# Reordering the work ahead of the first head in a transformer layer on one core

### What is the reference?

```python
mod = (silu(c) @ wmod)                          # sa, ca, ga, sb, cb, gb
h = layernorm(x) * (1 + ca) + sa                # x: 2048 x 128
qkv = einsum('bsd,dhf->bshf', h, w_qkv) + b_qkv # 16 heads, 3 x 64
q, k = rope(q), rope(k)
scores = q @ k.T / sqrt(192) + alibi            # per head, causal
attn = softmax(scores) @ v
x = x + ga * (einsum('bshd,hdm->bsm', attn, w_out) + b_out)
```

### What does the change do?

Loads are ordered by when they are first used, with a semaphore for each group, and the output weights are loaded near the end of the heads and scaled in the last slot. The norm, its square root, the turning and the split run in blocks of 512 tokens. Head 0 is projected and rotated ahead of the values and among their first tiles, and its operands are placed from value tiles 4 and 8 on. Its maxima are taken three banks a tile from tile 6 on. The projected blocks of heads 1 and 2 are copied out of PSUM by ScalarE (`take`) and rotated by GpSimd (`rotate`). Slot -1 is gone. Within the heads, the places of one projection, of some sums and of high and low parts move, and GpSimd gets two more strips a head from VectorE (`LOW_PAIRS`). The constant credit on all semaphores is taken out. The diff is cut to its core.

```diff
-PROJ_AT = [13, 14, 15, 16]
+PROJ_AT = [11, 14, 15, 17]
...
-SUM_AT = PROJ_AT
-HIGH_AT = [NPAIR + p for p in (2, 5, 7, 11)]
-LOW_AT = [NPAIR + p for p in (3, 6, 8, 12)]
+SUM_AT = [13, 14, 15, 17]
+HIGH_AT = [NPAIR + p for p in (2, 5, 7, 8)]
+LOW_AT = [NPAIR + p for p in (5, 6, 8, 12)]
...
-FIRST_PROJ_AT = [[1, 3, 5, 7], [8, 10, 12, 14]]
-LOW_PAIRS = (0, 1, 3, 8, 14, 15, 16, 17)
+FIRST = [e for e in range(len(RING)) if RING[e][0] == "max"]
+MAX_FROM, MAX_PER = 6, 3
+FIRST_PROJ_AT = {(0, 2): 0, (0, 3): 1, (1, 0): 3, (1, 1): 5, (1, 2): 7, (1, 3): 9, (2, 0): 11, (2, 1): 13, (2, 2): 15, (2, 3): 16}
+FIRST_HIGH_AT = {(0, 0): 0, (0, 1): 1, (0, 2): 2, (0, 3): 3, (1, 0): 7, (1, 1): 9, (1, 2): 11, (1, 3): 13}
+FIRST_ROPE_AT = {(0, 2): -1, (0, 3): 0}
+FIRST_LOW_AT = {(0, 0): 0, (0, 1): 1, (0, 2): 2, (0, 3): 3}
+PLACE_HIGH_AT, PLACE_LOW_AT = 4, 8
+STEPS = NT + 2
+def firsts(step):
+    n = (step - MAX_FROM) * MAX_PER
+    return FIRST[n:n + MAX_PER if step < STEPS - 1 else None] if step >= MAX_FROM else []
+def at_step(at, step):
+    return [of for of, n in at.items() if n == step]
+LOW_PAIRS = (0, 3, 8, 14, 16, 17)
 LOW_BY = [int(j % 2 == 0 or j // 2 not in LOW_PAIRS) for j in range(NS)]
+OUTPUT_AT = [6, 8, 11]
...
+        condition_loads = [(ccol[:, 0:1], c_col), (w_mod, wmod)]
+        bias_loads = [(bqk_sb[dst, :], bqk[src, 0, :]) for dst, src in HALVES]
+        table_loads = [*((cs[dst, 0, :], cossin[src, 0, :]) for dst, src in HALVES),
                        *((cs[dst, 1, :], cossin[src, 1, :]) for dst, src in OTHER_HALVES)]
+        late_loads = [(bvc[:], bv), (brow[:, 0, :], bout), (wg_sb[:], wg), (bg_sb[:, 0:1], bg),
+                      (b1_sb[:], b1), (b2_sb[:], b2)]
...
+            first_stats(0)
+            first_stats(1)
+            first_mean(0)
...
+            first_mean(1)
+            first_scale(0)
+            first_stats(2)
+            first_stats(3)
+            first_mean(2)
+            first_mean(3)
+            first_scale(1)
...
+                    wait(dve, s_rope, 3 * ROPES)
...
+            first = Head(0, 0)
+            first_low(0)
+            dve.wait_ge(s_bd, 1)
+            link(dve.tensor_reduce(vscale[:, 0:1], psV[:].rearrange("p a b -> p (a b)"), AX.X, ALU.max))
+            link(dve.tensor_scalar(vscale[:, 1:2], vscale[:, 0:1], 1e-30, 2.0 ** -15, ALU.max, ALU.mult))
+            link(dve.reciprocal(vscale[:, 2:3], vscale[:, 1:2]), "scale")
+            dve.wait_ge(s_ld_tab, 16 * (len(bias_loads) + len(table_loads)))
+            rope(first, 0, psB[:, 2, :])
+            first_low(1)
+            rope(first, 1, psB[:, 3, :])
+            first_low(2)
+            first_low(3)
+            dve.wait_ge(s_set, POOL_MAXIMA)
+            for step in range(-1, STEPS):
+                k = step % VR
+                if 0 <= step < NT:
+                    dve.wait_ge(s_vcopy_a, step + 1)
+                    if step >= VR:
+                        dve.wait_ge(s_vst[k], 32 * (step // VR))
+                    dve.scalar_tensor_tensor(prob_lo[:, 2 * k:2 * k + 2, :], psM if step % 2 else psS,
                                              vscale[:, 2:3], prob_hi[:, 2 * k:2 * k + 2, :], ALU.mult,
                                              ALU.subtract).then_inc(s_vcopy_v, 1)
-                for g in range(2):
-                    if t - 1 in FIRST_PROJ_AT[g]:
-                        b = FIRST_PROJ_AT[g].index(t - 1)
-                        rope(Head(0, g), b, psJ[:, b % 2, :])
-                    if t - 4 in FIRST_PROJ_AT[g]:
-                        low_block(Head(0, g), FIRST_PROJ_AT[g].index(t - 4))
+                for g, b in at_step(FIRST_ROPE_AT, step):
+                    rope(first, b, psB[:, b - 2, :])
+                for g, b in at_step(FIRST_LOW_AT, step):
+                    low_block(first.plus(g), b)
+                for e in firsts(step):
+                    reduce_bank(first, e)
+            maxima(first)
...
+            def take(g, b):
+                i = NB * (g - 1) + b
+                bias = bqk_sb[:, g:g + 1]
+                act.wait_ge(s_proj, NB * g + b + 1)
+                if i >= 2:
+                    act.wait_ge(s_rope, ROPES + 3 * (i - 2) + 3)
+                act.activation(taken[i % 2][0], psB[:, 0, :], ACT.Identity, bias=bias)
+                for dst, src in ((slice(0, DH), slice(DH, P)), (slice(DH, P), slice(0, DH))):
+                    act.activation(taken[i % 2][1][dst, :], psB[src, 0, :], ACT.Identity,
+                                   bias=bias[src, :]).then_inc(s_raw, 1)
...
+            def rotate(g, b):
+                t = slice(b * TB, (b + 1) * TB)
+                i = NB * (g - 1) + b
+                full, exchanged = taken[i % 2]
+                pool.wait_ge(s_raw, 2 * (i + 1))
+                pool.wait_ge(s_lo, NB * (g - 1) + b + 1)
+                pool.tensor_tensor(qk[:, t], full, cs[:, 0, t], ALU.mult).then_inc(s_rope, 1)
+                pool.tensor_tensor(rope_sin[:, b % 2, :], exchanged, cs[:, 1, t], ALU.mult).then_inc(s_rope, 2)
+                pool.wait_ge(s_rope, ROPES * g + 3 * b + 3)
+                pool.tensor_tensor(qk[:, t], qk[:, t], rope_sin[:, b % 2, :], ALU.subtract).then_inc(s_qk, 1)
+            def second_low(b):
+                t = slice(b * TB, (b + 1) * TB)
+                pool.wait_ge(s_hi, NB + b + 1)
+                pool.tensor_tensor(qk_parts[1][:, 1, t], qk[:, t], qk_parts[1][:, 0, t],
+                                   ALU.subtract).then_inc(s_lo, 1)
...
+            pool.wait_ge(s_ld_ext, 16)
+            pool.tensor_copy(Ql[:, 1, :], stage[:, T:2 * T]).then_inc(s_alibi, 1)
+            pool.memset(mxp[:], -3.0e38).then_inc(s_set, 1)
+            for b in range(NB):
+                sum_block(first, b)
+            projection_weights_low(first.plus(1))
+            for b in range(NB):
+                rotate(1, b)
+                if b == 1:
+                    projection_weights_low(first.plus(2))
+                if b:
+                    second_low(b - 1)
+            second_low(NB - 1)
+            for b in range(NB):
+                rotate(2, b)
...
+            first = Head(0, 0)
+            bound_values()
+            for b in range(2):
+                pe.wait_ge(s_v0, mark["hTl", b])
+                project(first, b, psB[:, 2 + b, :])
+            pe.wait_ge(s_wvh, 1)
+            pe.wait_ge(s_wvl, 1)
+            pe.wait_ge(s_v0, mark["scale"])
+            for step in range(STEPS):
+                if step < NT:
+                    if step >= 2:
+                        pe.wait_ge(s_vcopy_a, step - 1)
+                        pe.wait_ge(s_vcopy_v, step - 1)
+                    else:
+                        pe.wait_ge(s_mod, 4 * (step + 1))
+                    pe.wait_ge(s_v0, mark["hTl", step // TPB])
+                    tt = slice(step * P, (step + 1) * P)
+                    for c in range(2):
+                        cc = slice(c * TB, (c + 1) * TB)
+                        o = (psM if step % 2 else psS)[:, c, :]
+                        pe.matmul(o, hTh[:, tt], wv_hi[:, cc], start=True, stop=False)
+                        pe.matmul(o, hTh[:, tt], wv_lo[:, cc], start=False, stop=False)
+                        mm = pe.matmul(o, hTl[:, tt], wv_hi[:, cc], start=False, stop=True)
+                    mm.then_inc(s_vproj, 1)
+                for g, b in at_step(FIRST_PROJ_AT, step):
+                    if g == 0:
+                        pe.wait_ge(s_v0, mark["hTl", b])
+                        project(first, b, psB[:, b - 2, :])
+                    else:
+                        i = NB * (g - 1) + b
+                        if i:
+                            pe.wait_ge(s_raw, 2 * i)
+                        else:
+                            pe.wait_ge(s_rope, 3 * 2 + 3)
+                        project(first.plus(g), b, psB[:, 0, :])
+                for e in firsts(step):
+                    n, before = ring_before(e, False, False)
+                    if before:
+                        pe.wait_ge(s_rope, ROPES)
+                    else:
+                        pe.wait_ge(s_red, RING[n][1] + 1)
+                    if e == FIRST[0]:
+                        pe.wait_ge(s_set, POOL_MASKS)
+                    max_bank(first, e)
+            turn = RING.index(("turn", 0))
+            pe.wait_ge(s_red, NM)
+            turn_maxima(first, turn)
             pe.wait_ge(s_vcopy_a, NT)
             pe.wait_ge(s_vcopy_v, NT)
-            pe.wait_ge(s_v0, mark["brow"])
+            for p in range(SCORE_LEAD):
+                score(first, p)
+            pe.wait_ge(s_raw, 4 * NB)
...
+            sp.dma_start(stage[:, T:2 * T], ext.rearrange("h s r t -> (h s r) t")).then_inc(s_ld_ext, 16)
+            load_weights(first.plus(1))
+            for dst, src in late_loads:
+                sp.dma_start(dst, src).then_inc(s_ld, 16)
+            load_weights(first.plus(2))
             sp.wait_ge(s_alibi, 1)
```

(116 more changed lines are left out.)

277 lines of the change are left out of this document (144 added, 133 removed).

### Where does the old version spend its time?

How to read it: one execution, slowest core, us unless ns; L and a number is a source line. 1 busy time by engine, 2 the same in 40 slices (tenths; PEclk the granted TensorE clock), 3 DMA queues, 4 the chain that set the end, 5 groups by cost and what they waited for, 6 DMA issues and landing times. The chain is left out here.

```text
span 1158.8 us, 26414 instructions
## 1 busy us (share of the span) xinstructions
PE 1023.0 (88%) x10372; PEld 808.9 (70%) x10372; DVE 928.8 (80%) x1624; ACT 768.6 (66%) x964; POOL 673.9 (58%) x544
## 2 busy tenths in 40 slices
PE   1374899999999999999999999998996888999997
PEld 1152577777778787787787787777874756777775
DVE  4677779999999999999999999976832565888887
ACT  1143057777778678777787787767685466877775
POOL 0012068888889788888898888878689510000000
PEclk9988579999999999999999999979998898999999
DMA  7035662661843815527437256172621652043100
GB/s 207 36 146 173 104 132 44 110 132 25 149 90 63 152 39 115 129 25 150 88 66 152 48 106 132 28 142 61 162 93 48 245 115 49 2 82 50 33 10 10
DMA packets 134143, 108.45 MB, mean 94 GB/s; under 512 B 113241, under 2 KB 115810, under 8 KB 126978
## 3 DMA queue, kind: packets, MB, share of 16 engines
q1 hardware_dynamic: 134018, 106.75, 42.4%
HBM read 37.33 MB, written 18.94 MB: 49 GB/s over the span
## 5 line engine op out<-in xcount | busy, mean ns | idle before, releaser
L401 POOL TENSOR_TENSOR prob_lo<-prob,prob_hi 128x512 f16<-128x512 f32 (+1 forms) x448 | 530.0, 1208 | 82.6 <-ACT prob L774 79.8
L773 ACT ACTIVATE prob_hi<-psA 128x1024 f16<-128x1024 f32 (+1 forms) x288 | 281.8, 979 | 200.9 <-DVE prob_lo L401 88.2
L548 DVE TENSOR_REDUCE mxp<-psB 128x1 f32<-128x512 f32 (+3 forms) x640 | 348.3, 600 | 54.4 <-PE psB L964 38.4
L774 ACT ACTIVATE prob<-psA 128x1024 f32<-128x1024 f32 (+1 forms) x288 | 280.9, 975 | 0.0
L987 PE MATMUL psA<-Qx,Kx 69*128 69x512 f32 (+3 forms) x640 | 244.1, 386 | 26.5 <-ACT prob L774 26.3
L1017 PE MATMUL psB<-v,prob_hi 128*128 128x65 f16 x2176 | 235.1, 195 | 1.4 <-POOL prob_lo L401 1.4
L1017 PEld LDWEIGHTS psB<-v,prob_hi 128*128 128x128 f16 x2176 | 202.7, 97 | 46.2 <-issue 27.7
L1019 PE MATMUL psB<-v,prob_hi 128*128 128x64 f16 x2176 | 234.0, 196 | 0.0
L1021 PE MATMUL psB<-v,prob_lo 128*128 128x65 f16 x2176 | 232.5, 193 | 0.0
L990 PE MATMUL psA<-Ql,Kl 128*128 128x512 f32 (+3 forms) x640 | 232.2, 373 | 0.0
L959 PE MATMUL psB<-Kx,Qx 68*128 68x512 f32 (+3 forms) x640 | 208.7, 428 | 20.3 <-DMA Qx<-qk_parts 20.0
(11 more groups left out here) (179 smaller groups left out, 1384.2 us busy)
## 6 DMA issues: line engine op xcount, KB each, us to landing
Kl<-qk_parts SPq DMA_DIRECT2D x64, 256.0 KB, 6.2
Ql<-qk_parts SPq DMA_DIRECT2D x64, 256.0 KB, 6.2
Kx<-qk_parts SPq DMA_DIRECT2D x32, 256.0 KB
Qx<-qk_parts SPq DMA_DIRECT2D x32, 256.0 KB
v<-v_scratch SPq DMA_DIRECT2D x32, 256.0 KB, 6.2
att_scratch<-att SPq DMA_DIRECT2D x16, 512.0 KB, 6.8
v_scratch<-prob_hi SPq DMA_DIRECT2D x16, 256.0 KB, 2.1
v_scratch<-prob_lo SPq DMA_DIRECT2D x16, 256.0 KB, 2.3
```

The source lines that it names most:

```text
L401: engine.tensor_tensor(strip(prob_lo, h, j), prob[:, j % 4, c0:c1], strip(prob_hi, h, j), ALU.subtract).then_inc(s_pl[LOW_BY[j]], 1)
L548: red = dve.tensor_reduce(mxp[:, qt, k0 // TB:k0 // TB + 1], ring(k)[:, col:col + w], AX.X, ALU.max)
L773: act.activation(prob_hi[:, 2 * n:2 * n + 2, :].rearrange("p a b -> p (a b)")[:, c0:c1], scores, ACT.Exp)
L774: act.activation(prob[:, 2 * (p % 2):2 * (p % 2) + 2, :].rearrange("p a b -> p (a b)")[:, c0:c1], scores, ACT.Exp).then_inc(s_exp, 1)
```

### How fast was the old version?

| what | value |
|---|---|
| time, median of three runs | 1156.05 us (1155.32 to 1165.06) |
| the profiled execution's own time | 1160.57 us |
| its span | 1158.8 us |
| TensorE busy | 1023.0 us, 88% |
| VectorE busy | 928.8 us, 80% |
| ScalarE busy | 768.6 us, 66% |
| GpSimd busy | 673.9 us, 58% |
| mean granted TensorE clock | 0.95 of full speed |

### Faster or slower?

The edit saved 2.7% of the run time.

The changed kernel took 1126.16 us (median of four runs, 1123.19 to 1130.09) against 1155.68 us for the kernel before: a ratio of 0.9732, 95% interval 0.9669 to 0.9794. It is about 30 us faster, where 52 were forecast. A second set of runs of the unaltered changed kernel gave 0.9688 (0.9594 to 0.9781). The two profiled executions differ by more than the medians, 1160.57 to 1124.81 us, spans 1158.8 to 1123.0 us.

What follows compares the result with a forecast made beforehand. VectorE was taken to set the pace until the first head is attended, with TensorE nearly full from there. The first score 52 us earlier and nothing counted for the heads gave 1156 - 52 = 1104 us, range 1088 to 1121.

Steps and rivals of the forecast that it cites:

- The setup: Ahead of the first value matmul: loads by need and the norm in blocks start it at about 33 us, saving 27.
- Head 0's maxima among the value tiles: First value matmul to last maximum: VectorE's work of 50 us, with some stalls on placing, makes the stretch 54 us.
- From the last maximum to the first score: Before the first head: 8 us until the maxima's row and the values are loaded, first score at about 95 us.
- What the interleaving is worth: Values before the first head: head 0's maxima run between the value tiles, within a 54 us stretch.
- the rotations on GpSimd: Ahead of the heads: GpSimd's rotations of heads 1 and 2 run beside values and maxima, ending near 90 us.
- The heads: Sixteen heads: GpSimd has room for two more strips of 1.25 us a head, so neither gain nor loss.

### Why was the prediction right in direction and wrong in size?

The change made the kernel about 30 us faster (1155.68 to 1126.16 us). The cause is mainly the setup ahead of the first head: the first value matmul moved from 60.25 to 31.09 us, and that is 29 of the 37 us by which the first score came earlier. About 16 of these 29 us are one wait that the loads by need took away: with the norm's first square root made to wait for the tables and the alibi rows again, the first value matmul came at 47.4 us and the kernel took 1147.09 us, where the changed kernel took 1131.05 in the same set of runs.

The forecast was 1104 us, and the measured time is 22 us more. Of these, 15 were missing at the first score, which came 37 us earlier and not 52, and 2 more at the first weighted strip, 34.6 us earlier (156.5 to 121.9). The rest, some 5 us, is within what the runs of one kernel differ by: the profiled spans lie 35.8 us apart, the medians 29.5.

- **The setup.** The prediction put the first value matmul at about 33 us, a saving of 27. It was 31.09, a saving of 29. Right, and the loads by need are shown to carry 16 of them; the norm in blocks and the output weights, the other reasons that it gave, were not undone one by one.
- **Head 0's maxima among the value tiles.** This is the step that failed. The prediction took VectorE's work of 50 us, added 4 of stalls, and had the stretch last 54 us. The work was well sized (52.8 us), but the stretch took 67.5 us, since VectorE idled 14.7 us in it. I had taken the busiest engine's work for the length of a stretch in which all engines and one DMA queue take their work in order and wait for each other. The maxima need head 0's placed rows, which took from 50.2 to 59.3 us to be issued and land, and with TensorE standing 4.7 us for them the next value tiles stood too: about 6 us of VectorE's idle time lie right there. Some 7 more it stood in short waits for ScalarE's high parts of the values. Trying to step round the wait for the rows made it worse: with the maxima two tiles later and four a tile, TensorE waited 12.6 us for the three banks to be reduced, and the last maximum came at 106.8 us instead of 98.6. A later start alone was not tried.
- **From the last maximum to the first score.** The prediction allowed 8 us for the row of maxima and the values together; the measured gap was 11.7 us, so this term was too small as well. The row was ready at 99.7 us but sat in the queue behind stores and loads that the first score doesn't need. With the row sent first, the first score came at 103.3 us and the first weighted strip at 114.8 instead of 121.9. The total does not show it for certain: with the heads' old constants added the kernel took 1113.58 us against 1118.82 with those constants alone, a difference within the noise.
- **What the interleaving is worth.** With all of head 0's maxima after the value tiles, the last maximum came 10 us later but the first score only 0.6 to 2 us later, and the kernel took 1129.62 us, no different from the changed one. So of the 25 us that the prediction gave to this part, 8 came, counted to the first score (36.9 less 29.2), and they are not the interleaving's as the queue stands; how they divide between the rotations on GpSimd and the rest was not tried.
- **The heads.** The prediction counted neither gain nor loss, because GpSimd had room for two more strips a head. The two profiles bear out the sum, 733.1 us from the first weighted strip to the last in both, and GpSimd did have room, but that the sum came out is luck: two effects cancelled. With the heads' old constants behind the new setup, the heads took 722.6 us and the kernel 1118.82 us, some 7 us less than with the new ones in the same set of runs (there with later and denser maxima of head 0 and the row of maxima sent first). So with equal constants the heads after the new setup ran 10.5 us shorter in the profile than in the kernel before, and the new constants cost 10.5 us, which the prediction put at nothing. The new order shortens one wait of TensorE at the end of a head (1.34 to 0.79 us) and adds a second in every second head (0.9 to 1.2 us, for the next head's placed rows), and behind two of six such pairs the granted clock fell to the lower level, in the run with the row of maxima sent first behind five. Of 10.2 us in twelve heads, by an estimate, 6.7 went with the two falls and 3.5 with the rest, the waits among it. The places of the work and the division of the strips act together: with the old places and the new division the kernel took 1145.05 us, with the new places and the old division 1131.1 us; the first is worse than all old or all new, the second cannot be told from all new.

TensorE's clock blurs all totals here. The kernel before has the old constants too. Its profile shows one fall between 170 and 750 us, behind a wait of 1.65 us at 388 us, and lower clock until 168 us, 11 us into the heads, and from 760 to 774 us; with the old constants behind the new setup it was lower until 126 us, 3 us into the heads, and from 766 to 770 us. The runs of the kernel before spread over 1148.94 to 1165.27 us, those of the old constants behind the new setup over 1116.28 to 1120.65 us. Why the falls were rarer in the latter was not found. The Trainium skill, page "TensorE: Matmul & The Clock Gate", section "What's actually happening", says that the clock has two levels, and, of the start of a kernel, that how many matmuls run at the lower one differs between runs of the same kernel. The traces agree, here inside the heads too: two profiles of the changed kernel have two falls each and only one at the same head, and the second set of runs of the changed kernel spread over 25 us.

### What carries over to other kernels?

Work that is moved into the gaps of another stage is worth the time by which the next stage's first instruction moves, and not the sum of the gaps: here 10 us won at the last maximum were lost again to a row of 8 KB that stood behind transfers which could have waited. So order a DMA queue by who waits first, down to the last small transfer, before reordering engines. And where TensorE is nearly full, look at its longest wait in each period together with the granted clock, because a schedule that trades one wait for two short ones near each other can cost more than the one did (here 46.05 us a head became 45.9 to 46.9, and 49.6 to 49.8 with a fall).

### What did the runs show of the hardware?

In the changed kernel's profile the falls of the granted clock inside the heads came behind pairs of TensorE's waits, 0.79 us for ScalarE and some 3 us later about 1 us for placed rows, at 491.6 and 587.4 us, two heads apart; in the run with the row of maxima sent first they came at five such pairs from 210 us on, 96 to 99 us, two heads, apart. One head with the same first wait of 0.79 us and a second one of 0.36 us (at 442.6 and 444.7 us) had none, and neither had one with a second wait of 1.23 us (398.71 us). A wait of 1.34 us was followed by a fall once (295 us, old constants with the row sent first), while thirteen of 1.34 to 1.37 us in the run with the old constants alone were not. So the waits alone do not tell where a fall comes. With the row first, a profiled execution whose first strip came 7 us earlier ended 12 us later (span 1135.4 us at a granted clock of 0.944, against 1123.0 at 0.959). That is not shown to be the order's doing: executions of the unaltered changed kernel went from 1118.24 us at 0.963 to 1143.15 at 0.942.

The row of maxima took 5.7 us from issue to landing when it was issued behind the two value loads, and 3.0 us when it went ahead of them (issued at 100.1 us, first score at 103.25); the rows of the later heads took 1.8 us at the median. The Trainium skill, page "DMA: Bandwidth & Descriptors", section "Two DMAs through the same engine are not ordered", says that within one queue of one DMA engine descriptors start in order but are pipelined; these numbers are in line with that, and no run here shows the start of a single descriptor.
